# A macaron block on eight cores: x's first transfer first, one weight piece's subtract inside a gate chunk, TensorE's pauses filled, maxima moved to PSUM

## Chip, cores and metric

One Trainium2 chip, all 8 cores, the same program on each. The metric is the device time of the slowest core in microseconds.

## What is computed

x is 4 x 1024 x 256 in float32. Three steps: `x = x + 0.5 * ffn(layernorm(x))`, then a Mamba-2 block and an MLP with their own norms, each added to x, then the first step again with the same weights. The change lies in the first step:

```
gate = fp4_linear(x, w_gate)            # w_gate, w_up: 704 x 256
y = fp4_linear(x, w_up)
h = silu(gate) * y
return fp4_linear(h, w_down)            # w_down: 256 x 704
```

`fp4_linear` quantizes both operands in blocks of 16 along the contracted axis: scale = max(|block|) / 6, each value rounded to one of 0, 0.5, 1, 1.5, 2, 3, 4, 6 and multiplied by the scale again, and then takes the product.

## The kernel before

Each core holds 1024 rows of x, of which 512 are its own to put out: 8 tiles of 128 tokens, numbered from 0. In the first step all 8 tiles go through the quantized FFN. Nothing is planned at run time: `PLAN` (L1748) is one list of stages, and every engine walks through it and issues its own part of each stage (`run` in each engine's block), with semaphores between the engines. What stands earlier in PLAN is ahead in every engine's queue.

**The weights** come in six pieces j (L178): 0 and 1 are w_gate, 2 and 3 w_up, 4 and 5 w_down. `load_quantized` (L392) issues all transfers on SP in one order; odd pieces of w_gate and w_up take two (L400, and 64 rows at L405), and x is loaded in four transfers of two tiles each by `load_x` (L387), the first between pieces 1 and 2, the second between 2 and 3. A piece goes through the engines in stages:
- `amax`, `inverse`, `normal` (VectorE: L414 block maxima, L422 to L427 their inverse and scale, L435 the normalized values), `magnitude` (ScalarE: L350 and L352), `codes` (VectorE L440, then GpSimd L452 and L455, which leave the dequantized rows in wq).
- `turn_weights` (L458, L481): TensorE turns a piece in two halves u = 2j and 2j+1 of three 128x128 transposes each (L315), ScalarE copies each half out rounded, the high part (L484).
- `rest_weights` (L476, L486): TensorE subtracts the high part in PSUM (L325), ScalarE copies the rest, the low part (L489). Every product is then three matmuls: high by high, low by high, high by low (`matmul3`, L306).

**The tiles.** `first_ffn` k is one turn of a software pipeline (`ffn_pool`, `ffn_dve`, `ffn_act`, `ffn_pe`): tile k+4's statistics (VectorE L667, which waits for x's transfer), k+3's root and centring, k+2's quantization, k+1's turn into f_xT_hi and f_xT_lo, k's gate and up products, k-1's h and its quantization, k-2's turn of h and the down product. The first turns, k = -4 to -1, are set between the weight stages by hand in PLAN, each engine's order with them. Tile 0's own x goes through `first_x_turn_pe` (L828), `first_x_rest_pe` (L833) and `first_gate_up_pe` (L837). gate and up together are 1408 columns, in three chunks (512, 512, 384) of six matmuls each (`gate_up`, L819). Tile 0's first chunk needs pieces 0 and 1, its second (512 on) piece 2, its third piece 3.

Around the change: TensorE does tile 0's second chunk (`first_gate_up` BANK), then piece 3's two subtracts (`rest_weights` 3), then turns tile 1's x, subtracts its high part (L998) and does the third chunk. ScalarE goes from piece 3's low copies (L489) to tile 1's f_xT_hi (L729), piece 5's magnitude (L350, L352), tile 1's f_xT_lo (L764), tile 2's magnitude and tile 0's SiLU (L701). VectorE then forms h (L617), the block maxima of tile 3's x (L635) and of h (L639), multiplies the former by 1/std (L644), makes inverse and scale of both in `scales` (L331: L333, L334, L337) and normalizes x (L655) and h (L659). GpSimd's codes of piece 5 (L452, L455) run at that time; after them it takes tile 3's x (L571, L573) and then h (L585, L588).

`keep_going` (L319) fills a pause of TensorE with transposes of the identity whose result nobody reads; 14 of them stand ahead of piece 4's turns and 16 ahead of tile 0's h.

`largest` and `factor` (L630) say where block maxima and inverses lie: in PSUM for x alone and for every h but tile 0's, whose h and tile 3's x beside it have theirs in SBUF (`amax`, `inv`). For these `by_fives` gives the scales' output a view in groups of four (`uneven`).

## Time and profile before

| | |
|---|---|
| median of 3 runs | 250.94 us (250.64 to 251.24) |
| the profiled execution | 250.93 us |
| its span on the slowest core (2) | 249.2 us; the others 247.3 to 249.0 |
| busy on core 2 | TensorE 207.8, VectorE 187.9, ScalarE 158.1, GpSimd 143.4 us |
| moved by DMA | 8.08 MB, nearly all of it in the first 30 us |

The span runs from a core's first instruction to its last; the time of the execution is that of the slowest core with what lies around the span. Times in the rows are us from the core's first instruction. A bracket at the end of a row, as [1.31 <-DMA X], is the engine's idle time just before the instruction and what ended it. PEclk is the TensorE clock that was granted: 1.00 is 2.4 GHz and 0.50 is 1.2 GHz.

### The profile page before, as it was taken

Reading aid. Unit: us, or ns where it says so; the run is one execution under the profiler, and the core shown is the slowest. Engines: PE = TensorE matmul, PEld = TensorE weight load, DVE = VectorE, ACT = ScalarE, POOL = GpSimd, SP = SyncE. Lnnn points to the kernel's source line nnn. Section 1 sums busy time; section 2 is a strip of 40 time slices with the busy share of each in tenths; the row PEclk is TensorE's granted clock in tenths of the full one; section 3 lists DMA queues with packets and bytes.
Section 4 is the critical chain, followed back from the end, with each engine's and each line's share of the span. In section 5 each row is a group of like instructions: output and inputs, shape, how many; then the busy total and the mean of one; then the engine's idle time right before and its main releaser. Section 6 shows DMA issues by size and latency. Waiting matters only on the chain.

```text
span 249.2 us, 3763 instructions; the slowest of 8 cores (247.3 to 249.2 us)
## 1 busy us (share of the span) xinstructions
PE 207.8 (83%) x1227; PEld 167.1 (67%) x1227; DVE 187.9 (75%) x408; ACT 158.1 (63%) x344; POOL 143.4 (58%) x209
## 2 busy tenths in 40 slices
PE   0045678899999999799897899999998997999984
PEld 0023458678887799677575536666698997677874
DVE  3798975987898868764979887666956377799851
ACT  2358658647977777859949597662473567545651
POOL 3187874778577885495796746944614122526640
PEclk9999979999999999999999999999999999999999
DMA  5899500000000000000000100000000000000011
GB/s 146 260 321 327 102 0 3 3 0 0 0 3 0 4 0 0 0 4 0 0 0 0 24 0 1 0 4 0 1 3 0 3 0 0 0 4 0 0 44 43
DMA packets 8051, 8.08 MB, mean 32 GB/s; under 512 B 2592, under 2 KB 7200, under 8 KB 8032
## 3 DMA queue, kind: packets, MB, share of 16 engines
q1 hardware_dynamic: 8032, 7.84, 10.7%
q8 instruction: 10, 0.16, 0.3%
q14 instruction: 9, 0.07, 0.1%
HBM read 7.19 MB, written 0.52 MB: 31 GB/s over the span
## 4 chain that ended last, share of the span: by engine, by line
PE 48%; DVE 18%; ACT 14%; POOL 11%; issue 4%; DMA 3%; SPq 1%; DVEq 0%; POOLq 0%; ACTq 0%
PE gu L308 7%; PE gu L310 7%; PE gu L309 7%; POOL hq L585 4%; PE hT_ps L315 4%; POOL hq L588 3%; PE hT_ps L1559 3%; DMA X<-in_L_attn_x 3%; PE gu L315 2%; DVE xs_own L1271 2%; DVE h_room L684 2%; PE xd L308 2%; PE gu L1549 2%; PE xd L310 2%; PE xd L309 2%
## 5 line engine op out<-in xcount | busy, mean ns | idle before, releaser
L308 PE MATMUL gu<-gu_hi,f_xT_hi 128*128 128x512 f32 (+1 forms) x72 | 29.5, 409 | 2.2 <-ACT f_xT_lo L709 1.7
L309 PE MATMUL gu<-gu_lo,f_xT_hi 128*128 128x512 f32 (+1 forms) x72 | 28.0, 389 | 0.0
L310 PE MATMUL gu<-gu_hi,f_xT_lo 128*128 128x512 f32 (+1 forms) x72 | 28.0, 389 | 0.0
L585 POOL TENSOR_TENSOR hq<-h_magic,h_room 128x704 f32<-128x704 bf16 (+1 forms) x12 | 18.0, 1503 | 15.5 <-DVE h_room L684 15.5
L571 POOL TENSOR_TENSOR xq<-x_magic,f_xn 128x256 f32<-128x256 bf16 x12 | 8.3, 690 | 22.6 <-DVE f_xn L674 22.6
L308 PE MATMUL xd<-dn_hi,hT_hi 128*128 128x256 f32 x60 | 18.4, 307 | 1.4 <-ACT hT_lo L759 0.7
L315 PE MATMUL gu<-ident,wq 128*128 128x128 f32 x24 | 5.2, 357 | 16.9 <-POOL wq L455 15.7
L308 PEld LDWEIGHTS gu<-gu_hi,f_xT_hi 128*128 128x128 f32 x72 | 14.1, 195 | 4.4 <-ACT f_xT_lo L709 2.1
L310 PE MATMUL xd<-dn_hi,hT_lo 128*128 128x256 f32 x60 | 16.9, 281 | 0.0
L309 PE MATMUL xd<-dn_lo,hT_hi 128*128 128x256 f32 x60 | 16.9, 281 | 0.0
L588 POOL TENSOR_TENSOR hq<-hq,scale 128x704 f32<-128x704 f32 (+1 forms) x12 | 16.1, 1345 | 0.9
L315 PEld LDWEIGHTS gu<-ident,wq 128*128 128x128 f32 x24 | 4.0, 188 | 17.5 <-issue 15.8
L310 PEld LDWEIGHTS gu<-gu_hi,f_xT_lo 128*128 128x128 f32 x72 | 14.1, 196 | 2.3
L309 PEld LDWEIGHTS gu<-gu_lo,f_xT_hi 128*128 128x128 f32 x72 | 14.2, 197 | 1.3
L617 DVE TENSOR_TENSOR h_room<-h_room,gu 128x704 f32<-128x704 f32 x12 | 10.5, 878 | 3.7 <-ACT h_room L701 3.6
L308 PEld LDWEIGHTS xd<-dn_hi,hT_hi 128*128 128x128 f32 x60 | 11.3, 188 | 2.4 <-ACT hT_lo L759 1.6
L562 POOL TENSOR_TENSOR f_ve<-f_mv,eps 128x1 f32<-128x1 f32 x12 | 2.4, 204 | 17.7 <-DVE f_mv L610 17.7
L452 POOL TENSOR_TENSOR wq<-w_magic,w 128x768 f32<-128x768 bf16 x6 | 9.9, 1656 | 4.5 <-DVE w L440 4.5
L1736 DVE TENSOR_TENSOR d_h_lo<-d_h,d_h_hi 128x256 fp32r<-128x256 f32 x16 | 7.3, 463 | 6.7 <-ACT d_h_hi L1730 6.6
L1271 DVE SCALAR_TENSOR_TENSOR xs_own<-gu,taps,xs_own 128x511 f32<-128x511 f32 (+2 forms) x15 | 11.2, 749 | 0.5
L315 PE MATMUL hT_ps<-ident,hq 128*128 128x128 f32 x56 | 9.4, 278 | 2.6 <-POOL hq L588 1.9
L1271 DVE SCALAR_TENSOR_TENSOR xs_prefix<-gu,taps,xs_prefix 128x511 f32<-128x511 f32 (+2 forms) x15 | 11.2, 746 | 0.4
(358 smaller groups left out, 773.6 us busy)
## 6 DMA issues: line engine op xcount, KB each, us to landing
in_raw<-in_L_attn_in_proj_w SPq DMA_DIRECT2D x1, 1160.0 KB, 11.4
X<-in_L_attn_x SPq DMA_DIRECT2D x4, 256.0 KB, 8.3
fc_raw<-in_L_attn_fc_w SPq DMA_DIRECT2D x1, 1024.0 KB, 15.7
pj_raw<-in_L_attn_proj_w SPq DMA_DIRECT2D x1, 1024.0 KB, 16.9
w<-in_L_ffn_w_down SPq DMA_DIRECT2D x2, 352.0 KB, 8.7
out_raw<-in_L_attn_out_proj_w SPq DMA_DIRECT2D x1, 512.0 KB, 13.5
out_x<-X SPq DMA_DIRECT2D x4, 128.0 KB, 1.7
w<-in_L_ffn_w_gate SPq DMA_DIRECT2D x1, 384.0 KB, 4.1
```

Source lines behind the costliest of these rows:

```text
L308: pe.matmul(out, w_hi, m_hi, start=start, stop=False, skip_group_check=shared)
L309: pe.matmul(out, w_hi, m_lo, start=False, stop=False, skip_group_check=shared)
L310: return pe.matmul(out, w_lo, m_hi, start=False, stop=stop, skip_group_check=shared)
L315: m = pe.matmul(bank[:, n * P:(n + 1) * P], src, ident[:, :], is_transpose=True, start=(n == 0), stop=False, skip_group_check=True)
L452: pool.tensor_tensor(wq[j % 2][:, :], w_magic[j % 3][:, :], w[j][:, :], ALU.subtract)\
L571: pool.tensor_tensor(xq[:, par], x_magic[:, par], f_xn[:, par], ALU.subtract).then_inc(xcode_ready, 1)
L585: pool.tensor_tensor(hq[:, odd, cols], h_magic[:, odd, cols], h[:, odd, cols], ALU.subtract)\
L588: pool.tensor_tensor(blocks(hq[:, odd, cols], FP4_BLOCK), blocks(hq[:, odd, cols], FP4_BLOCK), spread(scale[:, odd, a // FP4_BLOCK:NBH], F ...
L617: dve.tensor_tensor(h[:, i % 2], g_act[:, i % 2], gu[i % 2][:, F:2 * F], ALU.mult).then_inc(gu_used, 1)
L1271: ins = dve.scalar_tensor_tensor(xs[g][:, ct, back:GT], bank[:, 0:GT - back], taps[:, ct, k:k + 1], xs[g][:, ct, back:GT], ALU.mult, ALU.add)
L1559: m = pe.matmul(yi[:, hd * HD:(hd + 1) * HD], mix[:, hd, :], dtx[:, hd, :], start=False, stop=(hd == NH - 1), skip_group_check=True)
L1736: dve.tensor_tensor(d_h_lo[:, q % RING, :], d_h[:, q % RING, :], d_h_hi[:, q % RING, :].bitcast(F32), ALU.subtract).then_inc(d_hlo_ready, 1)
```

## The change

- x's first transfer is issued ahead of all weights (the second stays ahead of piece 3), and tile 0's statistics (`first_ffn` -4) stand ahead of piece 0's maxima in PLAN.
- Piece 3's two subtracts move into tile 0's second gate chunk, behind its first three matmuls; ScalarE's part of `rest_weights` 3 keeps its place under the name `low_weights`.
- Tile 1's x is subtracted behind tile 0's third chunk, not ahead of it.
- `keep_going` comes in at three places: 12 ahead of tile 0's x turn, 6 ahead of its first gate chunk, 6 between the two halves of piece 3 (u = 7, ahead of the wait for piece 2's low part). Two sets become shorter: 14 to 8 and 16 to 10.
- The maxima and inverses for tile 0's h and tile 3's x lie in PSUM (`h0_scales`, in the bank of tile 0's second chunk), and the scales' output has its plain form.

```
         first_scales = [gu[1][:, 2 * BANK + n:2 * BANK + n + NBH + NBX] for n in (256, 320)]
+        h0_scales = [gu[0][:, BANK + n:BANK + n + NBH + NBX] for n in (0, 64)]
...
-        def uneven(ap):
-
-            return ap.rearrange("p (a b) -> p a b", b=4)
-
-        def scales(dve, ch, amax, inv, scale, used=None, sign=-1, by_fives=False):
+        def scales(dve, ch, amax, inv, scale, used=None, sign=-1):
...
-            dve.tensor_scalar(uneven(scale) if by_fives else scale, amax, sign / 6.0, sign * SCALE_MIN, ALU.mult,
+            dve.tensor_scalar(scale, amax, sign / 6.0, sign * SCALE_MIN, ALU.mult,
...
             for j, (src, part, at) in enumerate(jobs):
-                if j in (2, 3):
-                    load_x(sp, j - 2)
+                if j in (0, 3):
+                    load_x(sp, j // 3)
...
         def turn_weights_pe(pe, j):
             if 2 * j == EARLY:
                 pe.wait_ge(w_lo_ready, EARLY - 1)
-                keep_going(pe, bank_of(EARLY + 1), 14)
+                keep_going(pe, bank_of(EARLY + 1), 8)
...
                 elif held[u]:
+                    if u == EARLY - 1:
+                        keep_going(pe, xd, 6)
                     pe.wait_ge(w_lo_ready, held[u])
...
-            largest, factor = first_scales if base == 0 and not is_h else (amax_ps[odd], inv_ps[odd]) if hi_ > 0 and is_h else (amax[:, :], inv[:, :])
+            largest, factor = first_scales if base == 0 and not is_h else h0_scales if hi_ == 0 else (amax_ps[odd], inv_ps[odd]) if is_h else (amax[:, :], inv[:, :])
...
-                scales(dve, sch, largest[:, which], factor[:, which], scale[:, odd, which], by_fives=hi_ == 0)
+                scales(dve, sch, largest[:, which], factor[:, which], scale[:, odd, which])
...
         def first_x_turn_pe(pe):
+            keep_going(pe, hT_ps, 12)
             pe.wait_ge(xq_ready, 1)
...
             if a == 0:
+                keep_going(pe, gu[0], 6)
                 pe.wait_ge(xlo_ready, 1)
                 pe.wait_ge(w_lo_ready, 4)
             else:
                 pe.wait_ge(w_lo_ready, 6)
-            gate_up(pe, 0, a)
+            gate_up(pe, 0, a, None if a == 0 else lambda: rest_weights_pe(pe, 3))
...
                         pe.wait_ge(w_lo_ready, 2 * J)
-                        keep_going(pe, hT_ps, 16)
+                        keep_going(pe, hT_ps, 10)
...
             if not starting:
-                if not is_k or k == 0:
+                if not is_k:
                     rest_x()
...
                 gate_up(pe, k, 2 * BANK).then_inc(gu_ready, 1)
-            if starting:
+            if starting or k == 0:
                 rest_x()
...
-        PLAN = [("amax", 0), ("inverse", 0), ("normal", 0), ("magnitude", 0), ("first_ffn", -4), ("amax", 1), ("inverse", 1),
+        PLAN = [("first_ffn", -4), ("amax", 0), ("inverse", 0), ("normal", 0), ("magnitude", 0), ("amax", 1), ("inverse", 1),
...
-                ("amax", 5), ("inverse", 5), ("turn_weights", 3), ("first_gate_up", BANK), ("rest_weights", 3), ("codes", 4),
+                ("amax", 5), ("inverse", 5), ("turn_weights", 3), ("first_gate_up", BANK), ("low_weights", 3), ("codes", 4),
...
-                        elif what == "rest_weights":
+                        elif what in ("rest_weights", "low_weights"):
                             rest_weights_act(act, *n)
```

## Rows read from the trace of the kernel before

**Rows 1.** Spans and mean granted clock of the cores: core, time from first to last instruction, clock.
```profile
core 2: 249.2 us, clock 0.992
...
core 5: 248.5 us, clock 1.000
```

**Rows 2.** Busy time by stage, core 2: window, length, busy by engine (instructions), clock, DMA share, GB/s.
```profile
54.00:120.00 66.00, 62.14 (x385) 53.34 (x384) 50.44 (x112) 51.69 (x112) 45.17 (x51) 1.00 0.00 1
```

**Rows 3.** The chain of waits from the start, core 2: start, length, what.
```profile
1.27 0.48 SPq L400
...
2.38 6.49 DMA X<-in_L_attn_x
```

**Rows 4.** Transfers issued from 1.20 to 1.75, core 2: KB each, us from issue to landing.
```profile
w<-in_L_ffn_w_gate SPq DMA_DIRECT2D x1, 256.0 KB, 4.3
```

**Rows 5.** Timeline of core 2, VectorE and ScalarE, 4.8 to 12 us: start, length, engine, line, operation.
```profile
4.88 0.96 DVE L414 TENSOR_REDUCE gu<-w 128x48 f32<-128x768 f32 x1 [3.16 <-DMA w<-in_L_ffn_w_gate]
...
8.46 0.93 ACT L352 ACTIVATE w_magic<-w_magic,least_step 128x768 bf16<-128x768 bf16 x1
8.90 0.43 DVE L667 BATCH_NORM_STATS2 f_stats<-X 128x6 f32<-128x256 f32 x1 [1.31 <-DMA X<-in_L_attn_x]
...
9.24 0.94 DVE L414 TENSOR_REDUCE gu<-w 128x48 f32<-128x768 f32 x1
...
11.30 0.94 DVE L440 TENSOR_TENSOR w<-w_magic,gu 128x768 f32<-128x768 bf16 x1
```

**Rows 6.** Timeline of core 2, TensorE, 21 to 37 us.
```profile
21.78 0.69 PE L315 MATMUL xd<-ident,xq 128*128 128x128 f32 x2 [3.33 <-POOL xq L573]
...
26.87 0.80 PE L308 MATMUL gu<-gu_hi,f_xT_hi 128*128 128x512 f32 x1 [1.74 <-ACT f_xT_lo L709]
...
33.39 0.75 PE L315 MATMUL gu<-ident,wq 128*128 128x128 f32 x3 [1.27 <-ACT gu_lo L489]
33.79 0.78 PE L308 MATMUL gu<-gu_hi,f_xT_hi 128*128 128x512 f32 x1
...
36.50 0.47 PE L325 MATMUL hT_ps<-gu_hi,minus_ident 128*128 128x320 f32 x1
```

**Rows 7.** Timeline of core 5, TensorE, 33.5 to 38 us.
```profile
34.27 0.50 PE L308 MATMUL gu<-gu_hi,f_xT_hi 128*128 128x512 f32 x1
...
35.78 0.31 PE L325 MATMUL hT_ps<-gu_hi,minus_ident 128*128 128x320 f32 x1
...
36.08 0.38 PE L315 MATMUL xd<-ident,xq 128*128 128x128 f32 x2
```

**Rows 8.** Timeline of core 2, ScalarE, 30 to 38 us.
```profile
30.42 0.87 ACT L484 ACTIVATE gu_hi<-gu 128x384 fp32r<-128x384 f32 x2 [0.36 <-PE gu L315]
...
37.65 0.39 ACT L729 ACTIVATE f_xT_hi<-xd 128x256 fp32r<-128x256 f32 x1
```

**Rows 9.** Timeline of core 5, ScalarE, 33 to 42 us.
```profile
36.78 0.39 ACT L729 ACTIVATE f_xT_hi<-xd 128x256 fp32r<-128x256 f32 x1
```

**Rows 10.** Timeline of core 2, VectorE, 39 to 72 us.
```profile
43.44 0.97 DVE L644 TENSOR_SCALAR amax<-amax,f_rstd 128x16 f32<-128x16 f32 x1
...
45.97 0.47 DVE L655 SCALAR_TENSOR_TENSOR f_xn<-f_xn,f_rstd,inv 128x256 f32<-128x256 f32 x1
...
51.64 0.23 DVE L644 TENSOR_SCALAR gu<-gu,f_rstd 128x16 f32<-128x16 f32 x1
...
52.74 0.48 DVE L655 SCALAR_TENSOR_TENSOR f_xn<-f_xn,f_rstd,gu 128x256 f32<-128x256 f32 x1
```

**Rows 11.** Timeline of core 2, GpSimd, 40 to 53.5 us.
```profile
44.46 1.54 POOL L455 TENSOR_TENSOR wq<-wq,w_scale 128x768 f32<-128x768 f32 x1
...
48.25 0.73 POOL L571 TENSOR_TENSOR xq<-x_magic,f_xn 128x256 f32<-128x256 bf16 x1 [1.40 <-DVE f_xn L674]
```

**Rows 12.** Busy time and granted clock in two stretches, core 2 (columns as in rows 2).
```profile
35.00:36.70 1.70, 1.70 (x5) 1.31 (x5) 1.52 (x8) 0.00 (x0) 1.62 (x2) 0.50 0.00 0
50.90:53.50 2.60, 2.25 (x19) 2.02 (x20) 2.53 (x8) 0.27 (x1) 2.43 (x3) 1.00 0.00 0
```

## The prediction, made before the changed kernel was run

> **What bounds the kernel now.** I read the cores first. The metric is the slowest core, and the profiled execution took 250.93 us beside a span of 249.2 us on core 2, so 1.73 us lie around the span; 250.93 is the median of the runs (250.94) to within 0.01 us, so a sum made on this profile is a sum on the median. Core 5 is only 0.7 us shorter than core 2, and its mean clock is 1.000 where core 2 has 0.992 [rows 1]. A saving on core 2 alone is therefore worth at most 0.7 us until core 5 moves too: I make the sum for both.
>
> Then the stages. From 54 to 120 us TensorE is busy 62.14 of 66 us [rows 2]: the stretch is TensorE's, its work is untouched by the change, and no transfer runs there (DMA share 0.00). Every part of the diff lies ahead of 54 us. So the question is how much earlier tile 0's hidden values h reach TensorE, some 53 us into the span, and I let that shift run through to the end at full size.
>
> Before 54 us the chain of waits goes from engine to engine: X's first transfer, VectorE, GpSimd, TensorE, ScalarE, and again. No single engine bounds it, so each part is priced by what the chain loses there.
>
> **Part A: x's first transfer ahead of the weights.** VectorE has finished with weight piece 0 and stands 1.31 us until x lands, at 8.87; it then runs tile 0's statistics (8.90) and only at 9.24 the maxima of piece 1 [rows 3, 5]. After the change the statistics run in the first wait, so piece 1's maxima wait only for their transfer. On SP's queue x's issue, about half a us like its neighbour's 0.48 [rows 3], moves past the three issues of pieces 0 and 1. The bytes up to and including piece 1 are then the 960 KB that were those up to and including x, so I let it land at 8.87: gain 9.24 - 8.90 = **0.34 us**. Piece 0 becomes the second transfer, done when 640 KB are; the 256 KB issued second, which made 640, landed 4.3 us after 1.27, at 5.6 [rows 3, 4]. ScalarE's magnitude of piece 0 ended at 9.39 for maxima begun at 4.88, 4.51 us on [rows 5]. VectorE's next use of it came 2.06 us after piece 1's maxima began (11.30 against 9.24 [rows 5]), so it falls due at 10.96, and piece 0 may land as late as 6.4. Bounds: at best piece 1 lands when piece 0's work ends (5.6 and 2.7 for that work, 4.88 to 7.59, is 8.3), gain 0.9; at worst piece 0 takes the 6.5 us that x took [rows 3], from an issue at 1.4: 7.9, 1.5 us past 6.4. The transfer issued second is the nearest row; I take 0.34.
>
> **Part B: the second gate chunk and piece 3.** Here the cores differ. On core 2 TensorE stands 1.27 us for ScalarE's low copy, turns (33.39) and runs the six 128x512 matmuls from 33.79 to 36.50: 2.71 us [rows 6]. Core 5 runs the same six in 1.51 us, 34.27 to 35.78 [rows 7]. The granted clock says why: from 35.0 to 36.7 core 2 has 0.50, that is 1.2 of 2.4 GHz [rows 12], after the pause that ended at 33.39. So the half clock costs 1.20 us on the cores that fall, and nothing on the others.
>
> The change puts six fillers into this pause. Sixteen fillers and three of h's turns, all 128x128 transposes, took 2.25 us [rows 12], 0.12 each, so six take 0.7 and fit into 1.27; at half clock they would take 1.4 and overrun by 0.15, the price if the cover is gone. It also puts both subtracts behind the first three matmuls. On core 2 at full clock: turn 33.39, gate 33.77 (core 5's distance), three matmuls to 34.6, two subtracts to 34.9, three matmuls to 35.6, tile 1's turn (0.38) to 36.0; there ScalarE's copy f_xT_hi starts instead of at 37.65 [rows 8]: **1.66 us**. On core 5 TensorE's order keeps its length, so tile 1's turn still begins at 36.08 and ends at 36.46; the copy, which the two low copies held to 36.78 [rows 7, 9], starts then: **0.30 us**. From the copy to tile 0's SiLU ScalarE works without a gap, so the shift reaches VectorE's product. Tile 1's subtract, moved behind the third chunk (six 128x384 matmuls), ends some 0.7 us before ScalarE comes to its low copy, which stands behind piece 5's magnitude: it costs nothing, and what exceeds 0.7 us would delay SiLU, which is queued behind that copy.
>
> **The other fillers.** Twelve go into the 3.33 us ahead of x's first turn, six into the 1.74 us ahead of the first gate chunk [rows 6]. At half clock (0.24 us each) they take 2.8 and 1.4 us: the pauses hide them, and beyond that each costs 0.24 us directly. The shortened sets (14 to 8, 16 to 10) still end after the copies that they wait for and need nothing new. What a filled pause gives back is the clock of the first gate chunk and of piece 2's turns. That chunk's first matmul takes 0.80 us like core 2's 0.78 at 33.79, against 0.50 on core 5 [rows 6, 7], so it runs at the half level. Bounds: 0, and the 1.20 us that six matmuls lose there. ScalarE stands only 0.36 us for piece 2's first turn on core 2 [rows 8]; after that its own work binds. Being nearest to that row I take **0.40 us** on core 5, and nothing on core 2.
>
> The fillers are transposes, and here a rule speaks against the change. In the trace core 2 runs nothing but sixteen fillers and h's turns from 50.9 to 53.5 and keeps 1.00 [rows 12]. So transposes hold the clock here, and I count on it. The Trainium skill, "TensorE: Matmul & The Clock Gate", Part 4: PE-mode transpose, says that transposes do not count as activity for the clock in the way that matmuls do. By that rule no filler would help, and the sum would be rival 1's.
>
> **Part C: tile 0's maxima in PSUM.** On core 2 VectorE goes from L644 (43.44) to L655 (45.97) in 2.53 us for tile 0, and in 1.10 us (51.64 to 52.74) for tile 1, whose maxima lie in PSUM already [rows 10]. The 128x16 product took 0.97 us against 0.23; it ended at 44.41, as GpSimd passed from one operation of piece 5 to the next (44.46), and L655 starts at 45.97 as that one ends, at 46.00 [rows 10, 11]. So these small forms wait for GpSimd when they read SBUF, and not when they read PSUM. Gain 1.43 us. Next late is GpSimd: it stood 1.40 us before it took tile 3's codes at 48.25 [rows 11], and its piece 5 shifts only with A and B. So **1.40 us** reach h, on both cores. Bounds: 0, if the waits move to the operations after L655, and 1.43.
>
> **Sum.** Core 2: 0.34 + 1.66 + 1.40 = 3.40, span 245.8. Core 5: 0.34 + 0.30 + 0.40 + 1.40 = 2.44, span 248.5 - 2.44 = 246.06. Core 5 becomes the slowest: 246.06 + 1.73 = **247.8 us**.
>
> **The rivals.**
> 1. The fillers do not hold the clock. Core 2's second chunk stays at half clock: tile 1's turn still begins at 37.0 (36.50 and two subtracts), and the copy gains only what the two low copies held it, 0.2 us. 0.34 + 0.2 + 1.40 = 1.94; 249.2 - 1.94 + 1.73 = 249.0 us. For it: cores with pauses alike differ in their clock, so the state hangs on more than the pause, and one core of eight that falls is enough. Against it: the clock held by transposes [rows 12]. Chance 0.17.
> 2. Part A turns into a loss: piece 0 lands at its worst bound, 7.9, and VectorE and ScalarE start 1.5 us late. 247.8 + 1.5 = 249.3 us. For it: x was slow for its size. Chance 0.07.
> 3. Part C gives nothing: the waits for GpSimd move to the next operations. 247.8 + 1.4 = 249.2 us. Against it: tile 1's rows. Chance 0.05.
> 4. Slower: whatever follows x's rows in the queue is slow. After 5.6 the next 320 KB (64 of piece 1, 256 of x) took until 8.87, 98 KB per us. If x in front takes its 6.5 us, to 7.3, and the 704 KB of weights follow at that pace, piece 1 lands 7.2 us later, at 14.5: VectorE starts it 5.6 us late, 247.8 + 5.6 = 253.4 us. It decides against the change once piece 1 lands 3.1 us later than assumed, at 12.0. Against it: the 640 KB ahead of x came by 5.6. Chance 0.03.
> That the change does not do what it says I see only where a core's clock falls, which is rival 1. The forecast keeps 0.68.
>
> **How the numbers follow.** 247.8 is the likeliest case. Down: A at 0.9 (0.56 more) and a clock term of 0.8, between its bounds (0.4 more), make 246.8; I end at 246.7. Up: rival 1 at 249.0 is inside, so the range ends at 249.1. Left out are rivals 2 to 4, 0.15. About 0.2%, 0.5 us, is what a measurement of this kernel can tell from no change. Faster by more are the forecast and rivals 1 to 3, 0.97, less 0.05 for two of these coming together, which ends near no change: 0.92, 0.05 and, for rival 4, 0.03.
>
> **What would show it.** Right: tile 0's statistics ahead of the first maxima, and piece 1's maxima near 8.9; the second gate chunk in about 1.5 us and two subtracts on every core, with no clock of 0.50 before 40 us; L644 to L655 in 1.1 us for tile 0; h's first turn 2.4 us earlier on core 5, 3.4 on core 2, and the same distance from there to the end. Wrong: a core with 0.50 in the second chunk (rival 1), piece 1's maxima after 9.3 (rivals 2, 4), VectorE stretched elsewhere around 43 us (rival 3), or a distance from h's first turn to the end that has grown, so that the shift is not kept.

## The result, and the profile after

The changed kernel takes **248.2 us** (median of 3 runs, 247.92 to 248.45) against 250.94 before: ratio 0.9886, 95% interval 0.9867 to 0.9904. In the second group of experiments it ran again: 248.28 us, 0.9887 (0.9868 to 0.9907). Four of the kernels further down had one execution in a slower state, 250.4 to 265.4 us with a lower clock on one or both dies; their ratios leave it out, and without it their medians would be at most 0.13 us lower. The forecast was 247.8 with a range of 246.7 to 249.1; the time lies in it, 0.4 us above the forecast. One step went the wrong way all the same, and another gave more than was said.

The cores first, as in [rows 1] (span, mean granted clock). The slowest core is another one, and all eight now show a mean just under 1:

```profile
core 0: 246.6 us, clock 0.993
...
core 5: 244.9 us, clock 0.993
```

The profiled execution took 248.45 us, 1.85 around the span (1.73 before). To see where the time went, I cut every core's span at two events that the change does not touch: TensorE's first turn of weights (piece 0, line 316) and its first turn of h (tile 0). This table is read from the timelines of the eight cores; "copy" is ScalarE's f_xT_hi of tile 1, "codes" GpSimd's first operation on tile 0's h codes.

| us | before, core 2 | before, core 5 | after, core 0 | after, core 5 | before, all cores | after, all cores |
|---|---|---|---|---|---|---|
| first turn of weights at | 15.68 | 15.85 | 16.53 | 15.05 | 14.57 to 15.85 | 14.63 to 16.53 |
| from there to the copy | 21.97 | 20.93 | 19.95 | 19.78 | 20.91 to 22.12 | 19.68 to 20.10 |
| from the copy to the codes | 12.52 | 12.52 | 11.09 | 11.09 | 12.50 to 12.52 | 11.08 to 11.10 |
| from the first turn of weights to h's | 37.54 | 36.49 | 34.09 | 33.91 | 36.48 to 37.67 | 33.82 to 34.25 |
| from h's first turn to the end | 195.98 | 196.16 | 195.98 | 195.94 | 195.94 to 196.16 | 195.94 to 196.28 |

The middle stretch became 2.2 to 3.9 us shorter, the last one stayed, and the first grew: the latest of eight cores turns its first weights 0.68 us later.

**The start.** The chain of waits of core 0, the changed kernel (start, length, what), beside [rows 3]:

```profile
1.27 6.17 DMA w<-in_L_ffn_w_gate
...
7.46 0.97 DVE gu L411
...
10.17 0.87 DVE gu L411
...
16.53 1.51 PE gu L316 x6
```

VectorE's timeline of the same core, beside [rows 5]:

```profile
3.97 0.43 DVE L666 BATCH_NORM_STATS2 f_stats<-X 128x6 f32<-128x256 f32 x1 [2.25 <-DMA X<-in_L_attn_x]
7.46 0.96 DVE L411 TENSOR_REDUCE gu<-w 128x48 f32<-128x768 f32 x1 [3.07 <-DMA w<-in_L_ffn_w_gate]
...
10.08 0.95 DVE L411 TENSOR_REDUCE gu<-w 128x48 f32<-128x768 f32 x1
...
12.15 0.94 DVE L437 TENSOR_TENSOR w<-w_magic,gu 128x768 f32<-128x768 bf16 x1
```

Tile 0's statistics did move into the first wait (3.97). But piece 0 as the second transfer lands at 7.44, not at 5.6, and piece 1's maxima, which were to wait for their transfer, run without a gap behind piece 0's work. Over the eight cores piece 0's maxima begin at 5.56 to 7.46 us; before, at 4.08 to 4.99.

**The gate chunks.** TensorE's timeline of core 0, beside [rows 6, 7]:

```profile
19.11 2.60 PE L323 MATMUL hT_ps<-ident 128*128 128x128 f32 x12
22.64 0.44 PE L316 MATMUL xd<-ident,xq 128*128 128x128 f32 x2 [0.93 <-POOL xq L572]
...
24.65 0.82 PE L323 MATMUL gu<-ident 128*128 128x128 f32 x6
27.59 0.50 PE L309 MATMUL gu<-gu_hi,f_xT_hi 128*128 128x512 f32 x1 [2.12 <-ACT f_xT_lo L708]
...
28.92 0.63 PE L310 MATMUL gu<-gu_lo,f_xT_hi 128*128 128x512 f32 x1
...
34.26 0.50 PE L309 MATMUL gu<-gu_hi,f_xT_hi 128*128 128x512 f32 x1
...
35.08 0.31 PE L326 MATMUL hT_ps<-gu_hi,minus_ident 128*128 128x320 f32 x1
...
36.06 0.38 PE L316 MATMUL xd<-ident,xq 128*128 128x128 f32 x2
```

From the second chunk's first matmul to tile 1's turn 1.80 us pass: 1.5 for the six matmuls and 0.3 for the two subtracts, as on core 5 before [rows 7], and so on every core. The first chunk starts fast (0.50, where [rows 6] has 0.80) and turns slow in its middle. The busy time by stretch of the same core says why (columns as in rows 2):

```profile
19.10:21.70 2.60, 2.60 (x13) 2.35 (x11) 1.82 (x3) 2.42 (x6) 2.35 (x4) 1.00 0.98 325
...
28.50:31.50 3.00, 3.00 (x11) 2.24 (x9) 2.96 (x8) 1.91 (x5) 2.84 (x4) 0.50 0.16 34
32.00:36.50 4.50, 3.88 (x24) 3.19 (x25) 3.59 (x11) 3.65 (x9) 3.04 (x4) 1.00 0.00 0
```

A fall to 0.50, which is 1.2 of 2.4 GHz, comes 0.6 us after the pause of 2.12 us that ended at 27.59, and it comes on all eight cores, for about 3.5 us. (A *fall* means here and below that the granted clock goes from 1.00 to 0.50.) Before, four cores had theirs later, in the second chunk.

**The maxima.** VectorE's timeline of core 0, beside [rows 10]:

```profile
42.25 0.23 DVE L643 TENSOR_SCALAR gu<-gu,f_rstd 128x16 f32<-128x16 f32 x1
...
43.36 0.48 DVE L654 SCALAR_TENSOR_TENSOR f_xn<-f_xn,f_rstd,gu 128x256 f32<-128x256 f32 x1
```

and GpSimd's, beside [rows 11]:

```profile
45.00 0.55 POOL L563 TENSOR_TENSOR f_rstd<-f_ve,neg_half 128x1 f32<-128x1 f32 x1
45.64 0.73 POOL L570 TENSOR_TENSOR xq<-x_magic,f_xn 128x256 f32<-128x256 bf16 x1
...
47.57 1.53 POOL L584 TENSOR_TENSOR hq<-h_magic,h_room 128x704 f32<-128x704 bf16 x1
```

1.11 us between the two lines, where tile 0 had 2.53, and GpSimd takes tile 3's codes as soon as its own work is done, where it stood 1.40 us. The product (L643) takes 0.23 us in the middle of a GpSimd operation that runs to 43.2, where in SBUF it took 0.97 and ended as GpSimd passed from one to the next.

### The profile page after: what moved, and what is told of

It reads as the page before. It is cut to its first block, busy times and chain, and to the rows that moved or that the text cites. A ratio compares the mean times of both kernels' runs of the same rounds, so it can differ in the third digit from the quotient of the medians.

```text
span 246.6 us, 3787 instructions; the slowest of 8 cores (244.7 to 246.6 us)
## 1 busy us (share of the span) xinstructions
PE 207.6 (84%) x1239; PEld 167.2 (68%) x1239; DVE 186.4 (76%) x408; ACT 158.0 (64%) x344; POOL 143.3 (58%) x209
## 4 chain that ended last, share of the span: by engine, by line
PE 47%; DVE 20%; ACT 14%; POOL 11%; issue 4%; DMA 3%; SPq 0%; DVEq 0%; POOLq 0%; ACTq 0%
PE gu L309 7%; PE gu L311 7%; PE gu L310 6%; POOL hq L584 4%; PE hT_ps L316 3%; POOL hq L587 3%; PE hT_ps L1560 3%; DMA w<-in_L_ffn_w_gate 3%; DVE xs_own L1272 2%; DVE h_room L683 2%; PE xd L309 2%; PE gu L316 2%; PE gu L1550 2%; PE xd L311 2%; PE xd L310 2%
## 5 line engine op out<-in xcount | busy, mean ns | idle before, releaser
L309 PE MATMUL gu<-gu_hi,f_xT_hi 128*128 128x512 f32 (+1 forms) x72 | 28.8, 399 | 3.0 <-ACT f_xT_lo L708 2.1
L311 PE MATMUL gu<-gu_hi,f_xT_lo 128*128 128x512 f32 (+1 forms) x72 | 27.4, 380 | 0.0
L310 PE MATMUL gu<-gu_lo,f_xT_hi 128*128 128x512 f32 (+1 forms) x72 | 27.3, 379 | 0.0
L309 PEld LDWEIGHTS gu<-gu_hi,f_xT_hi 128*128 128x128 f32 x72 | 13.6, 189 | 5.2 <-ACT f_xT_lo L708 2.4
L310 PEld LDWEIGHTS gu<-gu_lo,f_xT_hi 128*128 128x128 f32 x72 | 13.7, 191 | 1.1
```

The lines of the kernel that those rows point to most:

```text
L309: pe.matmul(out, w_hi, m_hi, start=start, stop=False, skip_group_check=shared)
L310: pe.matmul(out, w_hi, m_lo, start=False, stop=False, skip_group_check=shared)
L311: return pe.matmul(out, w_lo, m_hi, start=False, stop=stop, skip_group_check=shared)
```

## The experiments

Twelve runs, in three groups of four. Each undoes a part of the changed kernel or varies it; one repeats it. "The 12" are the fillers ahead of tile 0's x turn, "the first 6" those ahead of the first gate chunk, "the second 6" those ahead of piece 3's second half, just before the second gate chunk. "Theory" and its number refer to the expectation above the measured time. The table has what the runs gave (median; ratio to the kernel before with its 95% interval) and what the timelines of the profiled execution show over its eight cores: the latest first turn of weights, the stretch from there to h's first turn, and the stretch from h's first turn to the end.

| kernel | time, us | ratio | latest first turn | to h's turn | to the end |
|---|---|---|---|---|---|
| changed kernel | 248.2 | 0.9886 (0.9867 to 0.9904) | 16.53 | 33.82 to 34.25 | 195.94 to 196.28 |
| the same again | 248.28 | 0.9887 (0.9868 to 0.9907) | 16.43 | 33.98 to 34.34 | 195.96 to 196.15 |
| x back in its old place | 248.19 | 0.9884 (0.9864 to 0.9904) | 15.90 | 33.87 to 34.83 | 195.96 to 196.08 |
| x second | 247.2 | 0.9847 (0.9823 to 0.9871) | 14.88 | 33.82 to 34.94 | 196.01 to 196.19 |
| no new fillers | 251.01 | 0.9992 (0.9974 to 1.001) | 16.32 | 34.76 to 36.06 | 195.95 to 197.55 |
| without the 12 and the first 6 | 249.96 | 0.9956 (0.9933 to 0.9978) | 15.73 | 34.26 to 34.80 | 195.95 to 197.59 |
| without the second 6 | 251.09 | 0.9994 (0.9976 to 1.0011) | 15.73 | 33.86 to 35.91 | 195.93 to 197.67 |
| subtract behind the chunk | 249.39 | 0.9949 (0.9923 to 0.9974) | 17.00 | 34.26 to 35.24 | 195.91 to 197.52 |
| maxima in SBUF | 250.48 | 0.9988 (0.9967 to 1.0009) | 16.29 | 35.22 to 36.29 | 196.01 to 197.06 |
| the same, 16 fillers | 250.65 | 0.9994 (0.9977 to 1.001) | 16.03 | 35.40 to 36.41 | 195.95 to 197.71 |
| x second, 18 fillers | 248.01 | 0.9872 (0.9852 to 0.9891) | 15.12 | 33.82 to 33.97 | 195.95 to 197.60 |
| x second, last pauses filled | 247.53 | 0.9865 (0.9846 to 0.9885) | 15.04 | 33.83 to 34.95 | 195.90 to 196.13 |
| x second, 18 and last pauses | 246.68 | 0.984 (0.9815 to 0.9865) | 15.87 | 33.82 to 34.00 | 195.95 to 196.15 |

### Where x's transfer belongs

**x back in its old place.**

```diff
-                if j in (0, 3):
-                    load_x(sp, j // 3)
+                if j in (2, 3):
+                    load_x(sp, j - 2)
```

with ("first_ffn", -4) back behind ("magnitude", 0) in the order of work.

> The changed kernel with Part A alone undone: x's first transfer again between weight pieces 1 and 2, and tile 0's statistics again behind piece 0's maxima and magnitude. Theory 1: x in front of piece 0 is a loss, since piece 0's maxima began at 5.6 to 7.5 us where they began at 4.3 to 4.9 before. Then TensorE's first turn of weights on the slowest core comes near 15.9 instead of 16.5 us, the stretch from there to h's first turn stays at 34.0 us, and the time is about 0.6 us below the changed kernel's: 247.6 us. Theory 2 (the prediction's own sum): Part A gives 0.34 us, and without it the time is 248.5 us. Theory 3: the start is hidden behind the later work on the slowest core, so 248.2 us within 0.2.

Measured: 248.19 us. The start is what theory 1 said (latest first turn 15.90), and the time is what theory 3 said. Part of the 0.63 us was lost again in the middle: the core with the latest first turn needed 34.34 us from there to h's, and core 3, which began at 15.59, stayed at 0.50 from 28 to 34.7 us and needed 34.83. Its h's first turn at 50.42 is the latest of the eight, 0.2 us ahead of the changed kernel's 50.62. A difference of 0.2 us is below what the runs can tell. So Part A's 0.34 us is not there: x in front and x in its old place take the same time.

**x second**, between pieces 0 and 1 (the condition is `j in (1, 3)`, the part `j // 2`), with the statistics queued as before.

> The changed kernel with x's first transfer issued second, between weight pieces 0 and 1, and tile 0's statistics queued behind piece 0's magnitude as in the kernel before. Theory 1: piece 0 as the first transfer lands as before (maxima begin at 4.3 to 4.9 us), x lands behind it near 7 us, so its statistics run while VectorE would stand, and piece 1's maxima begin at 8.2 to 8.7 us, when piece 1 lands: 0.3 to 0.8 us earlier than in the kernel before. First turn of weights at about 15.3 us on the slowest core, time about 247.0 us, 0.5 below x's old place. Theory 2: what counts is only that x lies ahead of piece 0 or not; then the time is that of x's old place, 247.6 us. Theory 3: x in second place delays piece 1 past 9.4 us, and the time is 248 us or more.

Measured: 247.2 us, theory 1. VectorE's timeline of core 0 in this kernel:

```profile
5.29 0.96 DVE L411 TENSOR_REDUCE gu<-w 128x48 f32<-128x768 f32 x1 [3.57 <-DMA w<-in_L_ffn_w_gate]
...
7.91 0.42 DVE L666 BATCH_NORM_STATS2 f_stats<-X 128x6 f32<-128x256 f32 x1
8.24 0.94 DVE L411 TENSOR_REDUCE gu<-w 128x48 f32<-128x768 f32 x1
```

On this core no idle time stands ahead of the statistics or of piece 1's maxima: piece 0 lands first, x while piece 0 is worked on, piece 1 while the statistics run. The maxima of piece 1 begin at 7.86 to 8.45 us over the eight cores, where the kernel before had 8.12 to 9.41 and the changed one 8.18 to 10.08. From the latest core of the one to that of the other, 9.41 to 8.45, this is the 0.9 us that the prediction gave as Part A's best bound, had by an order that it did not consider. The time's interval and the changed kernel's overlap by 0.0004. The profiles of the other kernels agree at the start: the latest first turn came at 15.73 to 17.00 us in the eight with x in front, at 15.85 and 15.90 in the two with x in its old place, and at 14.88 to 15.87 in the four with x second.

### What the fillers do

**No new fillers.** The three new calls of keep_going (12, 6 and 6) are taken out.

> The changed kernel without its three new sets of fillers (12 ahead of x's first turn, 6 ahead of the first gate chunk, 6 ahead of the second); the subtract inside the second gate chunk stays. Theory 1: the fillers hold TensorE's clock in the second gate chunk; without them some of the cores show a granted clock of 0.50 there, the chunk takes 2.7 instead of 1.5 us on them, and the time is 0.7 to 1.3 us above the changed kernel's: 248.9 to 249.5 us. Theory 2 (transposes do nothing for the clock, prediction's rival 1): the chunk's length is as in the changed kernel, and so is the time, 248.2 us within 0.2.

Measured: 251.01 us. Theory 2 is out, and theory 1 is right in kind and too small. TensorE's timeline of core 0 of this kernel:

```profile
22.44 0.69 PE L316 MATMUL xd<-ident,xq 128*128 128x128 f32 x2 [3.34 <-POOL xq L570]
...
27.52 0.79 PE L309 MATMUL gu<-gu_hi,f_xT_hi 128*128 128x512 f32 x1 [1.75 <-ACT f_xT_lo L706]
28.12 0.63 PE L310 MATMUL gu<-gu_lo,f_xT_hi 128*128 128x512 f32 x1
```

These two turns took 0.44 us behind twelve fillers, and the first matmul 0.50; here they take 0.69 and 0.79. The granted clock reads 1.00 here, too, so at this early place the level is to be read from the lengths: 0.63 us is what the same form takes in the stretch at 0.50 above. On the seven cores that keep the clock in the second chunk the way from the first turn of weights to the copy is 20.62 to 20.64 us, 0.5 to 1.0 more than with fillers (19.68 to 20.10). On core 2 the second chunk falls to 0.50, and it needs 21.93. The rest of the loss lies elsewhere: cores 2, 5 and 7 are at 0.50 once more from 101 or 102 us on, and need 197.5 us from h's first turn to the end where the others need 196.0.

**Without the second six alone.** The call ahead of piece 3's held turns is taken out, 12 and 6 stay.

> The changed kernel without the six fillers ahead of the second gate chunk alone; the sets of 12 and 6 ahead of it stay. Theory 1: these six keep the clock in the second chunk; without them some cores show 0.50 there, the chunk takes 2.7 instead of 1.5 us, the copy of tile 1's x starts up to 1.4 us later, and the time is 249.0 to 249.6 us. Theory 2: the chip takes the fall that the earlier fillers bring forward into the first chunk, and the clock is back at 31 us with or without the six: 248.2 us within 0.3.

Measured: 251.09 us, theory 1 in kind. Theory 2 would have had the fall spent in the first chunk. Busy time by stretch of core 2 shows that it is not:

```profile
26.80:29.80 3.00, 3.00 (x10) 2.32 (x10) 2.82 (x9) 1.33 (x3) 2.92 (x3) 0.50 0.49 61
...
33.40:36.60 3.20, 3.20 (x10) 2.53 (x9) 2.92 (x10) 1.37 (x4) 2.90 (x2) 0.50 0.00 0
102.00:105.00 3.00, 3.00 (x15) 2.90 (x14) 1.10 (x3) 1.82 (x4) 2.00 (x2) 0.50 0.02 5
```

Five cores fall a second time between 32 and 38 us, behind the unfilled pause of 1.27 us; core 0 falls there for the first time, and core 1 is at 0.50 in one piece from 31 to 37.5. TensorE's timeline of core 2 at that place:

```profile
32.98 0.55 PE L316 MATMUL gu<-ident,wq 128*128 128x128 f32 x3 [1.27 <-ACT gu_lo L486]
33.36 0.78 PE L309 MATMUL gu<-gu_hi,f_xT_hi 128*128 128x512 f32 x1
```

In the profiles of the eleven runs that keep this set no core of 88 begins a fall between 30 and 45 us. Without it seven of eight do here, four of eight did before the change, and one of eight in no new fillers. The way to the copy is 20.98 us on core 0 and 21.54 to 21.76 on the other six, where the changed kernel has 19.68 to 20.10. Cores 2 and 6 fall a third time near 101.5 us.

**Without the twelve and the first six.**

> The changed kernel without the two early sets of fillers (12 ahead of x's first turn, 6 ahead of the first gate chunk); the six ahead of the second gate chunk stay. Theory 1 (the prediction's term, 0.40 us on a core whose clock is kept): the first chunk and piece 2's turns run at half clock again, TensorE's stretch from its first turn of weights to h's first turn is 0.4 to 0.8 us longer than 34.0, and the time is 248.6 to 249.0 us. Theory 2: the six that stay fall into a pause that follows work at half clock, do not bring the clock up, and the second chunk runs slow on some cores: 250 to 251 us, as without any of the three sets (251.01). Theory 3: only the six count: 248.2 us within 0.3.

Measured: 249.96 us. In the profile it is theory 1 at its upper end: 34.77 to 34.80 us on five cores, and no core at 0.50 in the second chunk, which disproves theory 2. Core 4 shows a fall from 100 to 103.3 us, which makes it the slowest. The profiled execution (248.97) is 1 us below the median. The mean clocks of the other executions behind the ratio say what goes with the rest: in the two fastest, 248.63 and 248.69, no core's is below 0.999; in the other seven, 248.97 to 250.49, the slowest core's is 0.992 or 0.993, as core 4's is here by that one fall. At what place those cores fell is not on record.

**Subtract behind the chunk.** Piece 3's two subtracts stand behind the second chunk again (the stage has its old name, `rest_weights`, in PLAN), so its low copies start later; the fillers stay. The cut of the diff:

```diff
-            gate_up(pe, 0, a, None if a == 0 else lambda: rest_weights_pe(pe, 3))
+            gate_up(pe, 0, a)
```

> The changed kernel with the fourth weight piece's subtract back behind the second gate chunk and both low copies with it; all fillers stay. Theory 1 (the prediction's 0.30 us on a core whose clock is kept): ScalarE's low copies start 0.7 us later, with 1.2 instead of 0.5 us of idle ahead of them, and the copy of tile 1's x 0.3 us later; time 248.5 us. Theory 2: the subtract's place is worth the whole 0.7 us: 248.9 us. Theory 3: nothing, 248.2 us.

Measured: 249.39 us, more than all three. The stretch itself obeys theory 1: ScalarE's low copies have 1.20 us of idle ahead of them instead of 0.52 on the changed kernel's core 0, and a core that never fell (core 2) needs 20.12 us to the copy, where such cores of the changed kernel's second execution need 19.85: 0.27. ScalarE's timeline of core 2:

```profile
34.58 0.44 ACT L488 ACTIVATE gu_lo<-hT_ps 128x320 fp32r<-128x320 f32 x1 [1.20 <-PE hT_ps L326]
```

In this profile the rest lies elsewhere: core 0 got piece 0 only at 7.9 us (first turn 17.00), and core 4 fell near 100 us and needed 197.5 to the end. Which of these the other executions have is open, and whether the subtract's place has a part in them is not shown.

### What Part C is worth

**Maxima in SBUF**, with the old form of the scales' output.

> The changed kernel with Part C alone undone: tile 0's maxima of h in SBUF again, with the product in its old form. Theory 1: VectorE's stretch from the end of the maxima to the largest of the rounding step takes 2.5 us again instead of 1.1, GpSimd stands before tile 0's codes follow, and the time is 1.4 us longer: 249.6 us. Theory 2: by now GpSimd sets the end here, through its piece 5 and tile 3's codes, so that the maxima's place gives less than 0.5 us: 248.2 to 248.7 us.

Measured: 250.48 us, 2.3 more. The wait is as theory 1 had it: 12.50 us from the copy to the codes on every core, 1.41 more than 11.09; VectorE's two lines are 2.54 us apart, here on core 0:

```profile
41.15 0.97 DVE L647 TENSOR_SCALAR amax<-amax,f_rstd 128x16 f32<-128x16 f32 x1
...
43.69 0.47 DVE L658 SCALAR_TENSOR_TENSOR f_xn<-f_xn,f_rstd,inv 128x256 f32<-128x256 f32 x1
```

The product's 0.74 us more are the place's alone, as its form is the same in both kernels. The operation that writes the scales takes 0.94 instead of 0.20; it has both its place and its form changed, and no run divides these 0.74 us. But five cores also lose 0.7 to 1.1 us after h's first turn. Busy time by stretch of core 0:

```profile
45.00:49.00 4.00, 2.52 (x12) 1.42 (x11) 3.93 (x9) 3.74 (x8) 2.96 (x3) 1.00 0.00 2
49.50:52.50 3.00, 2.48 (x11) 1.98 (x10) 2.49 (x7) 0.41 (x1) 2.61 (x5) 0.50 0.00 0
```

TensorE stands for 1.22 us ahead of 47.26 there and for 0.26 us ahead of its fillers at 48.67; the clock falls at 49.4.

**The same, 16 fillers.**

> The changed kernel with Part C undone, as in the kernel with tile 0's maxima in SBUF (250.48 us), and with 16 fillers again ahead of h's first turn instead of 10. That kernel lost 2.3 us, 1.4 of it ahead of h's first turn; on five of its eight cores the clock was 0.50 from about 49 to 53 us, and their stretch from h's first turn to the end was 0.8 us longer. Theory 1: the shortened set is to blame for the fall; with 16 no core falls there and the time is 249.6 us. Theory 2: the fall begins 0.4 us into the set and comes from the pauses before it; with 16 it stays: 250.5 us within 0.3.

Measured: 250.65 us, theory 2 in the time. The set's length alone does not set off the fall: cores 5 and 6 still have it at 48 or 49 us, two instead of five, and cores 0 and 7 have one near 102 instead.

### What the clock does, and a better version

**The changed kernel again.**

> The changed kernel once more, beside the others of this group. x's old place gave the same time (248.19 us) although its slowest core began its first turn of weights 0.63 us earlier; there one core stayed at a granted clock of 0.50 for 7.5 us behind the first gate chunk's start, where every core of the changed kernel stayed there for 3.4 us. Theory 1: the long stretches at 0.50 come by chance in both, and this look shows one or more on some core; the slowest first turn is again at 16.0 to 16.6 us; 248.2 us within 0.3. Theory 2: x in front shortens them by its place; then all eight cores show 3.4 us again.

Measured: 248.28 us, and neither theory. Five of the eight cores show no fall at all ahead of 40 us, three one of about 3.5 us; the slowest first turn (16.43) is as expected. Their stretches to h's turn differ little for it (33.98 to 34.01 without a fall, 34.30 to 34.34 with one). The five differ from the three in more than the fall: x's turn took 0.69 us behind the twelve fillers there, so TensorE was still at the lower level; the six fillers took longer, and the pause ahead of the first chunk was 0.7 to 1.0 us instead of 2.1. The price of a fall is not fixed either: three of the eight cores that fell in the first execution needed 33.82, less than the five here.

**x second, 18 fillers** instead of 6 ahead of the first gate chunk.

> The kernel with x's first transfer second (247.2 us) and 18 instead of 6 fillers ahead of the first gate chunk, so that TensorE's pause there shrinks from 2.1 us to about 0.6. Theory 1: that pause is what lets the clock fall behind the first chunk's start; with it filled no core shows 0.50 ahead of 40 us, the cores that stayed there for 7.5 us gain 0.6 to 0.8 us, the others little, since ScalarE does not wait for the first chunk's turns any more; 246.5 us. Theory 2: the fall comes whatever stands in that pause; 247.2 us within 0.3. Theory 3: the fillers run at half clock (0.24 us each, 4.3 us) and delay the first chunk by about 1.3 us; 248.3 us.

Measured: 248.01 us, although theory 1's mechanism is there: no core at 0.50 ahead of 40 us, all stretches to h's turn at 33.82 to 33.97 us. That the pause of 2.1 us goes with this fall shows in all profiles of the eleven runs with both early sets: of 57 cores with that pause 54 fell between 0.7 us ahead of the first chunk's first matmul and 1.5 us behind it, and of 31 cores with 1.0 us or less none fell ahead of 30 us. What was won is lost near 100 us. TensorE's timeline of core 2 in this kernel:

```profile
22.77 2.13 PE L323 MATMUL gu<-ident 128*128 128x128 f32 x18
25.72 0.50 PE L309 MATMUL gu<-gu_hi,f_xT_hi 128*128 128x512 f32 x1 [0.82 <-ACT f_xT_lo L708]
...
96.30 0.49 PE L326 MATMUL hT_ps<-hT_hi,minus_ident 128*128 128x512 f32 x1 [0.69 <-ACT hT_hi L743]
97.48 0.44 PE L316 MATMUL hT_ps<-ident,hq 128*128 128x128 f32 x2 [0.69 <-ACT hT_lo L748]
...
99.56 0.41 PE L309 MATMUL xd<-dn_hi,hT_hi 128*128 128x256 f32 x1
```

and its busy time by stretch:

```profile
95.00:99.00 4.00, 2.51 (x17) 1.77 (x16) 3.41 (x9) 3.68 (x8) 0.73 (x1) 1.00 0.00 0
99.20:102.20 3.00, 3.00 (x14) 2.90 (x14) 1.16 (x4) 1.78 (x4) 1.99 (x2) 0.50 0.02 5
```

Cores 2 and 5 fall here and need 1.5 us more to the end. The two pauses of 0.69 us around the subtract stand in every kernel but the next two; only some cores and executions fall behind them.

**The last pauses filled**, in x second and in x second with 18:

```diff
+                    if i == TILES - 2 and base == 0:
+                        keep_going(pe, banks[2], 5)
                     pe.wait_ge(hhi_ready, 2 * i + 1)
```

and the same ahead of the wait for the low copy.

> The kernel with x's first transfer second (247.2 us) and two sets of five fillers in the two pauses of 0.69 us around the subtract of the last tile but one of the first stage, at 96 to 98 us. Theory 1: no core of it fell to 0.50 near 100 us in its profile, so there is nothing to win: 247.2 us within 0.3, and no fall there. Theory 2: some of its executions do have that fall on the slowest core; then 246.8 us. Theory 3: the fillers delay the waits that follow them, up to 0.3 us: 247.5 us.

Measured: 247.53 us, 0.3 above 247.2, with intervals that overlap: nothing to win where nothing fell. Theories 1 and 3 are not told apart by it; theory 2 is out.

> The same two sets of five in the kernel with x second and 18 fillers ahead of the first gate chunk (248.01 us), where two of eight cores were at 0.50 from 98 or 99 us on for 3.5 us and their stretch from h's first turn to the end was 1.5 us longer. Theory 1: the two pauses of 0.69 us set off that fall; with fillers in them no core falls there, and the time follows h's first turn (48.96 us on the slowest core, 49.29 with 6 fillers): 246.8 us, ahead of every kernel so far. Theory 2: the fall comes from something else, and stays: 248.0 us within 0.3.

Measured: **246.68 us**, theory 1, and the lowest median of all; its interval ends at 0.9865, below that of the changed kernel. TensorE's timeline of core 2:

```profile
95.37 0.71 PE L323 MATMUL gu<-ident 128*128 128x128 f32 x5
96.22 0.50 PE L326 MATMUL hT_ps<-hT_hi,minus_ident 128*128 128x512 f32 x1
96.56 0.71 PE L323 MATMUL gu<-ident 128*128 128x128 f32 x5
97.41 0.44 PE L316 MATMUL hT_ps<-ident,hq 128*128 128x128 f32 x2
...
98.88 0.28 PE L309 MATMUL xd<-dn_hi,hT_hi 128*128 128x256 f32 x1
```

and the spans and mean clocks of its cores:

```profile
core 2: 244.4 us, clock 1.000
core 3: 245.9 us, clock 1.000
```

The sets end just ahead of what they wait for and delay nothing, and all eight cores have a mean clock of 1.000. The mean clocks of all executions behind the ratio say the same: in x second with 18 fillers each of the four has one or two cores at 0.992 or 0.993, 7 of 32 cores in all; with the two pauses filled no core of 32 is below 0.999. So filling these pauses removes the fall. What it is worth in time is less certain: medians of 248.01 against 246.68, whose intervals still overlap a little (0.9852 to 0.9865).

## Why the prediction came out as it did, step by step

- **Part A (+0.34) failed.** The step that failed is "the transfer issued second is the nearest row", that is, piece 0 at 5.6 us. Over the eight profiled executions with x in front the slowest core's maxima of piece 0 began at 6.66 to 7.94 us. The limit worked out beside it, 6.4, was near the mark: core 0's 7.44 is 1.04 past it, and its first turn of weights came 1.02 later than the 15.51 that the sum implied for the slowest core (15.85 - 0.34). But what bound was not ScalarE's magnitude, from which the 6.4 came: piece 1's maxima begin 2.62 us behind piece 0's (10.08 against 7.46), as VectorE works on piece 0 all that time, and by that 8.90 asks for piece 0 by 6.28. Of the signs named, piece 1's maxima after 9.3 showed on four cores. I had one core's row for a transfer whose landing differs by 1.9 us between cores, in a time that the slowest of eight sets. Rival 2 named the mechanism; at 0.07 its chance was far too low. Its price shows at the start, 0.68 us on the latest core of this profile; undoing Part A alone changed the time by nothing that the runs can tell.
- **Part B's subtract (0.30 on a core that keeps its clock)** was right: the way to the copy was 20.91 to 20.93 us on such cores before, 20.62 to 20.64 with the change but no new fillers, a gain of 0.29, and 0.27 by undoing it alone.
- **The other fillers (0.40 on core 5, none on core 2)** were too small: from 20.63 without fillers to 19.68 to 20.10 with them is 0.5 to 1.0 us. On core 2 the way to the copy fell by 2.28 us (21.97 to 19.69), where 1.66 + 0 was said, so the term taken at nothing was not nothing. How the 2.28 divide is not shown: without the two early sets core 2 needed 20.64, 1.33 less than before, and cores 0, 1 and 6, where the clock rose earlier, 20.13 to 20.38. By these the early sets gave it 0.4 to 1.0. ScalarE's idle 0.36 us [rows 8], from which I took the small value, was not a cap on it.
- **"No clock of 0.50 before 40 us" failed**: all eight cores fell in or just ahead of the first chunk. The six fillers were sized for the half clock, 1.4 of 1.74 us. Behind the twelve the clock was up already, six took 0.82 us, and TensorE stood 2.12 us before the chunk. The prediction asked whether the fillers fit into the pause, not how much of it they leave open. Twelve more fillers there took the falls away on all eight cores, at 248.01 us against 247.2 with x second, intervals overlapping.
- **Rival 1 (fillers do not hold the clock)** is out by no new fillers, 251.01 us. The only difference between that kernel and the changed one is transposes, and the two turns behind them take 0.69 instead of 0.44 us, on all eight cores of each profile (in the changed kernel's second execution five cores had 0.69 there and came up behind the next six). By the Trainium skill, "TensorE: Matmul & The Clock Gate", Part 4: PE-mode transpose, transposes would have changed nothing; here the measurement decides against that rule, as [rows 12] had suggested.
- **Part C (1.40)** was right: 1.43 us from the copy to the codes on every core (12.52 to 11.09), 1.41 by undoing it, place and form together.
- **The shift kept to the end** was right: 196.0 us before and after.

Together: the slowest span came out at 246.6 instead of 246.06. The start is 1.02 late, the middle 0.30 shorter than said (34.09 against 36.49 - 2.10), the end 0.18 shorter than core 5's was. That the forecast came this near the median is partly luck: it rests on a miss in one term and a shortfall in another, which nearly cancel.

The prediction did not see that an undone part costs more than the part gives. By their times, undoing C costs 2.3 us, the fillers 2.8 and the subtract 1.2, 6.3 in all, and the whole change gives 2.7. In the profiles part of each excess is a fall at a place far behind, 0.7 to 1.1 us near 49 and 1.5 near 100. That undoing a part brings these falls on is not shown: x second with 18 fillers has those near 100 as well and opens no pause. In the stretch to h's first turn a fall of about 3.5 us cost up to 0.5 us and one of about 7 us 0.8 to 1.1, against the 33.82 of cores that did not fall in x second with 18 fillers.

## What to carry to other kernels

A transfer that is moved to the front makes every other one late: work out for each transfer the latest time that costs nothing, and compare it with the slowest core's landing, not with one core's row; here the second place beat both the first and the old one by 1 us. Measure a part between two events that it does not touch, since the whole time also has what the clock does elsewhere. Pauses of a waiting TensorE that are filled with cheap transposes, to the end of the pause and not beyond it, delayed nothing here and were worth 2.8 us, 0.5 to 1.0 of it in their own stretch. Size such a set by what the transposes take at the full clock, and look at what stays open: 54 of 57 cores fell around a pause of 2.1 us that six fillers had left.

## What the runs showed of the hardware that was not expected

- The clock can fall while TensorE is fully busy, shortly after a pause has ended: 3.0 of 3.0 us busy at 0.50 from 99.2 to 102.2 us, behind two pauses of 0.69 us that ended at 96.30 and 97.48 (x second, 18 fillers, core 2); and at 28.2 us, behind a pause of 2.12 us that ended at 27.59 (changed kernel, core 0). Pauses of 0.69 us were followed by a fall on some cores and executions and not on others; the pause of 2.1 us ahead of the first chunk went with one on 54 of 57 cores.
- Most falls ended after about 3.5 us, some only after about 7 (core 3 with x in its old place: 0.50 from 28 to 34.7 us throughout). What tells the two apart is open.
- Early in the span the granted clock reads 1.00 while the forms take their half-clock lengths (0.63 us for a 128x512 matmul against 0.40 later). There the lengths are the better witness.
